# The second layer's first feed-forward and its full attention as one block by sequence

**Trace summary.** One profiled execution on the slowest core, in us unless ns is written; L12 is line 12 of the kernel. 1 busy time (PEld: TensorE's weight loads), 2 busy tenths in 40 slices (PEclk: granted clock), 3 DMA queues, 4 the chain that ended last, 5 costly groups with the idle time before them and its releaser, 6 DMA issues. The chain is left out here.

```text
span 2389.9 us, 40305 instructions
## 1 busy us (share of the span) xinstructions
PE 2117.3 (89%) x15567; PEld 1165.4 (49%) x15567; DVE 1547.4 (65%) x2995; ACT 1193.1 (50%) x2102; POOL 518.1 (22%) x836
## 2 busy tenths in 40 slices
PE   5988998796999898899699999989957957999999
PEld 3665665474666566445212222234535745455454
DVE  7986896656886897401888888641087778057650
ACT  4774773254774675321267877742133643242421
POOL 4331330213331331000544343100013110000000
PEclk8999999897999999999789999999988977999999
DMA  4000000001000000000211111000000110000000
GB/s 143 4 6 3 4 4 5 6 3 51 4 4 5 1 7 6 27 0 1 90 49 43 44 52 35 19 10 0 0 5 3 41 51 10 0 1 1 1 9 9
DMA packets 47681, 45.16 MB, mean 19 GB/s; under 512 B 33026, under 2 KB 37826, under 8 KB 46722
## 3 DMA queue, kind: packets, MB, share of 16 engines
q1 hardware_dynamic: 38386, 34.90, 4.8%
q0 software_dynamic: 9104, 7.68, 1.2%
HBM read 34.18 MB, written 4.46 MB: 16 GB/s over the span
## 5 line engine op out<-in xcount | busy, mean ns | idle before, releaser
L2306 DVE TENSOR_REDUCE fa_top<-psum 128x1 f32<-128x1024 f32 x256 | 299.4, 1217 | 48.7 <-PE psum L2205 48.7
L2282 ACT ACTIVATE fa_prob<-psum 128x512 f32<-128x512 f32 x512 | 275.2, 597 | 98.4 <-PE psum L2247 98.1
L758 POOL TENSOR_TENSOR turn_a<-turn_a,turn_b 128x1024 f32<-128x1024 f32 x64 | 151.1, 2361 | 286.2 <-DVE turn_b L976 286.2
L2173 POOL DMA_DIRECT2D area_a<-fa_parts_dram x240 | 133.1, 557 | 141.7 <-issue 141.4
L2247 PE MATMUL psum<-fa_stack_q,fa_stack_k 74*128 74x512 bf16 x512 | 159.2, 394 | 4.5 <-ACT fa_prob L2282 2.0
L775 PE MATMUL psum<-area_a,zt 128*128 128x512 f32 x256 | 135.7, 655 | 24.3 <-ACT k_t L907 14.3
L549 DVE TENSOR_TENSOR scaled<-psum,area_b 128x512 f32<-128x512 f32 x8 | 5.5, 691 | 213.1 <-PE psum L518 213.1
L2260 PE MATMUL psum<-fa_prob,fa_pair_v 128*32 128x512 f32 x1024 | 139.7, 618 | 0.0
L3597 PE MATMUL psum<-hidden_a,area_b 128*128 128x512 f32 x256 | 112.5, 592 | 0.0
L2203 PE MATMUL psum<-fa_stack_k,fa_stack_q 64*128 64x512 bf16 x256 | 88.1, 410 | 27.1 <-DVE fa_top L2306 19.9
L3597 PE MATMUL psum<-hidden_b,area_b 128*128 128x512 f32 x256 | 111.5, 592 | 0.0
(11 more groups left out here) (400 smaller groups left out, 4651.0 us busy)
## 6 DMA issues: line engine op xcount, KB each, us to landing
area_b<-in_L_ffn SPq DMA_DIRECT2D x2, 2888.0 KB, 9.4
fa_stack_q<-fa_parts_dram SPq DMA_DIRECT2D x144, 32.0 KB
fa_stack_k<-fa_parts_dram SPq DMA_DIRECT2D x144, 32.0 KB
area_a<-fa_parts_dram POOLq DMA_DIRECT2D x120, 32.0 KB, 2.3
fa_parts_dram<-fa_prob SPq DMA_DIRECT2D x12, 256.0 KB, 2.5
area_a<-in_L_ffn SPq DMA_DIRECT2D x1, 2482.0 KB, 18.2
moved_halves<-y SPq DMA_DIRECT2D x16, 127.0 KB
area_a<-fa_parts_dram POOLq DMA_DIRECT2D x120, 16.0 KB, 2.3
```

The source lines that it names most:

```text
L758: nc.gpsimd.tensor_tensor(turn_a[:], turn_a[:], turn_b[:], ALU.add).then_inc(rotary_sums.handle, 1)
L2173: pool.dma_start(to[at:at + D, :, :], parts_dram[b, which, pair[which]].rearrange("(h d) t -> d h t", d=D)[:, 2 * q:2 * q + 2, tokens]).th ...
L2282: nc.scalar.activation(prob[:, (2 * s + j) % RING, half * CHUNK:(half + 1) * CHUNK], slot_bank("scores", n), ACT.Exp, scale=float(D) ** -0 ...
L2306: nc.vector.tensor_reduce(top[:, g % 2, j, t:t + 1], psum[:, 2 * j:2 * j + 2, :].rearrange("p a n -> p (a n)"), AX.X, ALU.max, negate=True ...
```

**Starting point.**

| | us |
|---|---|
| three runs | 2387.69, 2388.55, 2384.38 |
| median | 2387.69 |
| the profiled execution | 2391.73 |
| its span | 2389.9 |
| its mean granted clock | 0.943 |

**Reference program.**

```
x = x + 0.5 * _L1_ffn_ref(_layernorm(x))
x = x + _L1_attn_ref(_layernorm(x))

def _L1_ffn_ref(x, ...):            # 128 -> 512 -> 512 -> 512 -> 128
    h = silu(x @ w1.T * s1) * (x @ w2.T * s2)
    h = gelu(h @ h1.T * t1)
    h = gelu(h @ h2.T * t2)
    return h @ w3.T * s3

def _L1_attn_ref(x, ...):           # 16 heads of 8
    q, k, v = heads(x @ wq.T + bq), heads(x @ wk.T + bk), heads(x @ wv.T + bv)
    q = q * cos + rotate_half(q) * sin
    k = k * cos + rotate_half(k) * sin
    attn = softmax(q @ k.T * 8 ** -0.5)
    return (attn @ v) @ wo.T + bo
```

**Change tried.** The two stages become one, `ffn_and_full_attention`. The feed-forward goes by sequence, in two passes of 16 groups over two chunks each (`TernaryPasses`); its hidden tensors use the upper halves of the stacks. The second pass (sequence 1) is laid between the first sequence's attention work: products of units 0 and 1 ahead of the groups, units 2 and 3 behind groups 0 and 1, values of chunks 0 and 1 behind groups 2 and 3, and from group 6 on the maxima of steps 0 to 18 (EARLY = 19), one behind each half group. The second sequence's turns, products and values go into the stream's steps 1 to 6 (LATE_TURNS, LATE_PRODUCTS, LATE_VALUES), its casts on ScalarE into steps 4 to 9 (LATE_HIGH, LATE_MIDDLE), its parts into two rotating buffers instead of one room for all. The high part of unit 6 waits until the queries of units 4 and 5 are stored. Maxima inside the stream begin at step 8. The inversion moves one step of maxima later, and its four multiplications go to GpSimd; the last pair's stay on VectorE. The weights of the attention are fetched by SyncE inside the block.

```diff
+class TernaryPasses:
...
+    def pe_group(self, pe, p, at, parts=slice(0, TF_PARTS)):
+        nc, M = self.core.nc, TF_PARTS
+        step, i, m = self.place(at)
+        name, source = (("h1", self.ha), ("h2", self.hb))[step]
+        n = p * self.groups + at
+        if parts.start == 0:
+            if m == 0 and step == 0:
+                pe.wait_ge(*self.gated.at((p * 2 + i + 1) * M))
+                if p and i == 0:
+                    pe.wait_ge(*self.added.at(p * 2))
+            elif m == 0:
+                pe.wait_ge(*self.acted.at(p * self.groups + (i + 1) * M))
+            if n >= 3:
+                pe.wait_ge(*self.acted.at(n - 2))
+        for e in range(parts.start, parts.stop):
+            last = nc.tensor.matmul(self.hid_bank(n), self.w(name)[:, e * TF_HID + m * P:e * TF_HID + (m + 1) * P], source[:, i, e, :],
+                                    start=(e == 0), stop=(e == M - 1), skip_group_check=True)
+        if parts.stop == M:
+            last.then_inc(self.hid.handle, 1)
...
+def ffn_and_full_attention(core, own):
...
-    STEPS, AHEAD, LAG, RING = PAIRS * T, T + 3, 2, 6
+    STEPS, AHEAD, EARLY, LAG, RING = PAIRS * T, T + 3, 2 * T + 3, 2, 6
...
-    norm = ChunkNorm(core, x, y, 1e-5, begun=NEXT_CHUNKS)
...
+    there = core.sem(f"weights_{'ab'[area]}_arrived")
+    norm = NormQueue(core, x, y, 1e-5, [0, 1, 2, 3, 0, 1, 2, 3])
...
+        ha, hb = (t[:, H // 2:H, :].rearrange("p h n -> p (h n)").bitcast(F32).rearrange("p (i m n) -> p i m n", i=2, m=TF_PARTS)
+                  for t in (stack_q, stack_k))
+        ffn = TernaryPasses(core, own, norm, (ha, hb, gate, scaled), range(BATCH))
...
+        LATE_TURNS, LATE_PRODUCTS, LATE_VALUES = {1: 6, 2: 7}, {2: 4, 3: 5, 4: 6, 5: 7}, {4: 2, 6: 3}
+        LATE_HIGH, LATE_MIDDLE = {4: 4, 5: 5, 6: 6, 8: 7}, {5: 4, 6: 5, 7: 6, 9: 7}
...
+        FIRST_MAXIMA = ffn.groups - 1 - (EARLY - 1) // 2
...
-        def dve_normalise(dve, g, link):
+        def normed_part(g, n):
             b, q = g // PER_SEQ, g % PER_SEQ
-            if g < PAIRS - 1:
-                dve.wait_ge(*turned_taken.at(g + 1))
-            else:
-                dve.wait_ge(*turned.at(g + 1))
+            out = y[:, b * T:(b + 1) * T, q * 2 * D:(q + 1) * 2 * D].rearrange("p (a s) (j d) -> p a s j d", a=2, j=2)
+            return out[:, n % 2, :, n // 2, :]
+
+        def dve_invert(dve, g):
+            dve.wait_ge(*turned_taken.at(g + 1))
             if g:
                 dve.wait_ge(*normed.at(g))
-            got = turned_sums[:] if g < PAIRS - 1 else by_token(turned_bank(g))
+            nc.vector.reciprocal(rec[:], turned_sums[:, :, :, D]).then_inc(inverted.handle, 1)
+
+        def pool_normalise(pool, g):
+            pool.wait_ge(*inverted.at(g + 1))
+            for n in range(4):
+                last = nc.gpsimd.tensor_tensor(normed_part(g, n), turned_sums[:, :, n, 0:D], rec[:, :, n:n + 1].to_broadcast([P, 4, D]),
+                                               ALU.mult)
+            last.then_inc(normed.handle, 1)
...
+                for u in range(3):
+                    third(u)
+                place_second(pool, 0, 0)
+                third(3)
+                place_second(pool, 0, 1)
...
+                    if g == 1:
+                        norm.pool_root(pool, 6)
+                        norm.pool_root(pool, 7)
+                        for u in range(4, len(UNITS)):
+                            third(u)
+                    if g >= 2:
+                        pool_normalise(pool, g - 2)
+                pool_normalise(pool, PAIRS - 2)
...
+                norm.pe_turn(pe, 0, psum[:, 2, :])
+                norm.pe_turn(pe, 1, psum[:, 3, :])
+                ffn.pe_up(pe, 0)
+                norm.pe_turn(pe, 2, psum[:, 7, :])
+                ffn.pe_up(pe, 1)
+                pe.wait_ge(*norm.taken.at(3))
+                norm.pe_turn(pe, 3, psum[:, 7, :])
+                for at in range(ffn.groups):
+                    ffn.pe_group(pe, 0, at)
+                ffn.pe_down(pe, 0)
+                ffn.pe_down(pe, 1)
+                ffn.pe_up(pe, 2)
+                norm.pe_turn(pe, 4, psum[:, 7, :])
+                ffn.pe_up(pe, 3)
+                pe.wait_ge(*norm.taken.at(5))
+                norm.pe_turn(pe, 5, psum[:, 7, :])
                 product(0)
                 product(1)
...
+                for at in range(ffn.groups):
+                    n = 2 * (at - FIRST_MAXIMA)
+                    ffn.pe_group(pe, 1, at, slice(0, 2))
+                    if n > 0:
+                        maxima(n - 1)
+                    ffn.pe_group(pe, 1, at, slice(2, 4))
+                    if n >= 0:
+                        maxima(n)
+                    if at < 2:
+                        product(2 + at)
+                    elif at < 4:
+                        value_product(at - 2)
+                ffn.pe_down(pe, 2)
+                ffn.pe_down(pe, 3)
...
-                    if s + AHEAD < STEPS:
-                        for _ in pe_max(pe, s + AHEAD):
-                            pass
+                    if EARLY <= s + AHEAD < STEPS:
+                        maxima(s + AHEAD)
...
+                    if s in LATE_TURNS:
+                        wait_for_slot(pe, "stream", LATE_TURNS[s])
+                        norm.pe_turn(pe, LATE_TURNS[s], slot_bank("stream", LATE_TURNS[s]))
+                    if s in LATE_PRODUCTS:
+                        product(LATE_PRODUCTS[s])
+                    if s in LATE_VALUES:
+                        value_product(LATE_VALUES[s])
...
                     act.wait_ge(*rotated.at(u + 1))
+                    if u == 6:
+                        act.wait_ge(*q_stored.at(48 + 96))
...
+                high_part(0)
+                middle_part(0)
+                for at in range(ffn.groups):
+                    ffn.act_gelu(act, 1, at)
+                    if 2 <= at < 4:
+                        take_values(at - 2)
+                    if at < 3:
+                        high_part(at + 1)
+                        middle_part(at + 1)
+                load_table(EXP_AND_LN)
...
+                    if s in LATE_VALUES:
+                        take_values(LATE_VALUES[s])
+                    if s in LATE_MIDDLE:
+                        middle_part(LATE_MIDDLE[s])
+                    if s in LATE_HIGH:
+                        high_part(LATE_HIGH[s])
...
+                units(range(4))
                 dve.wait_ge(*cleared.at(4))
+                for s in range(EARLY):
                     dve_max(dve, s, link)
-                    if s >= AHEAD + T + LAG + 2 and (s - AHEAD - LAG - 2) % T == 0:
-                        dve_normalise(dve, (s - AHEAD - LAG - 2) // T - 1, link)
+                ffn.dve_add(dve, 2)
+                dve.wait_ge(*ffn.added.at(3))
+                norm.dve_stats(dve, 6)
+                ffn.dve_add(dve, 3)
+                norm.dve_normalise(dve, 6)
+                dve.wait_ge(*ffn.added.at(4))
+                norm.dve_stats(dve, 7)
+                norm.dve_normalise(dve, 7)
+                units(range(4, 8))
+                for s in range(EARLY, STEPS):
+                    dve_max(dve, s, link)
+                    if s >= AHEAD + T + LAG + 3 and (s - AHEAD - LAG - 3) % T == 0:
+                        dve_invert(dve, (s - AHEAD - LAG - 3) // T - 1)
...
-          ("L1_ffn", ternary_ffn_and_next_chunks, 1), ("L1_attn", l1_attn, 0), ("L1_ffn", ternary_ffn_and_four_bit_weights, 1),
+          ("L1_ffn", ffn_and_full_attention, 1), ("L1_ffn", ternary_ffn_and_four_bit_weights, 1),
```

More of the change, by code:

```diff
@@ L2225, in l1_attn @@
                 taker_of.append((turned_taken, turns_sums(s) + 1))
+            if s in LATE_TURNS:
+                slot_of["stream", LATE_TURNS[s]] = len(taker_of)
+                taker_of.append((norm.taken, LATE_TURNS[s] + 1))
+            if s in LATE_VALUES:
+                slot_of["late values", LATE_VALUES[s]] = len(taker_of)
+                taker_of.append((v_taken, LATE_VALUES[s] + 1))
             if turns_out(s, 3) is not None:
@@ L2424, in value_product @@
                 def value_product(c):
-                    pe.wait_ge(*norm.taken.at(CHUNKS))
-                    if c >= 2:
-                        pe.wait_ge(*v_taken.at(c - 1))
+                    pe.wait_ge(*norm.taken.at(5 + c))
+                    if c < 2:
+                        pe.wait_ge(*cleared.at(1))
+                        pe.wait_ge(*norm.taken.at(6))
+                        wait(pe, v_taken, c)
+                    else:
+                        wait_for_slot(pe, "late values", c)
@@ L2504, in _ @@
[L2504 to L2510 removed]
+                                   value_bank(c).rearrange("p (m d) -> p m d", d=D)).then_inc(v_taken.handle, 1)
```

423 lines of the change are left out of this document (273 added, 150 removed).

**Outcome.** The kernel now needs 1.1% less time.

The changed kernel took 2363.4 us, the median of four runs (2353.4 to 2368.8), beside 2388.1 for the kernel before on the same chip: a ratio of 0.989, 95% interval 0.985 to 0.993. Five later runs gave 2360.9 and 0.988 (0.986 to 0.990). So 25 to 28 us less; predicted were 33.2 less, and 2355. The first median lies in the stated range (2342 to 2370) and 1.4 us above the forecast's own part of it (2348 to 2362), in the band of the rival "more given back"; the later one lies inside that part.

A forecast was written before the change was run, and what follows sets the result against it. Time was lost between feed-forward and stream, in low clock behind it and in a stall per pair; VectorE binds the maxima, TensorE the later stream. 39.3 - 14.4 + 8.3 = 33.2 us saved, about 2355; range 2342 to 2370.

The forecast's parts named there:

- more given back: Rival: late GpSimd, late first stacks or lasting half clock in the early stream; 10 to 15 us less saved, 2367; chance 0.18.
- Part 1: Second feed-forward pass takes in the products and 19 steps of maxima, so the stream starts earlier: 39.3 us saved.
- Part 2: Stream's steps 0 to 13 take over the second sequence's turns, products and values, with three new waits: costs 14.4 us.
- Part 3: End of each pair in the stream: multiplications to GpSimd, inversion one step later; 0.64 us a pair, 8.3 saved (5 to 13).
- 2.4 a step: Sign of being wrong: maxima inside the second feed-forward pass running slower than 2.4 us a step.
- step 6: Early stream: ScalarE waits for unit 5's stores before writing unit 6's high part, holding TensorE; 5.9 us.
- step 13: Early stream: TensorE waits for pair 3's second stacks, issued by GpSimd only behind its subtraction of unit 7; 2.4 us.
- step 9: Early stream: VectorE must split unit 7 before reading step 19's maxima, so TensorE's next maxima wait; 1.9 us.
- clock term: Early stream: the new stalls cost one to two steps at half rate; 2.7 us added.
- GpSimd doesn't relieve: Rival at pair ends: the rows block alone decides or TensorE's write is late otherwise; 5 us gain at most, 2358; within forecast's 0.66.
- More is hidden: Rival in the early stream: step 6's wait is short and the clock holds; 9 us more saved, 2346; chance 0.12.
- stayed for good: Slower rival: the low clock, once taken in step 7, stays; through three pairs the time would be 2418; chance 0.04.

The follow-up runs named there:

- long: The changed kernel's first profiled execution, code unaltered: the block took 572.4 us against 599.0 for the kernel before; steps 0 to 14 took 56.25.
- last yardstick: The changed kernel run again unaltered, for the third time: the block took 562.3 us, steps 0 to 14 took 53.08, the kernel 2353.7.
- halved reads: Changed kernel with VectorE reducing only 512 of each head's 1024 scores in the 19 early steps: the phase of maxima took 44.7 us instead of 46.98.
- halved Part 3: Changed kernel with the four multiplications back on VectorE, the inversion kept one step later: 22.11 us a pair; timed 2362.0, ratio 0.987.
- both edits: Changed kernel with pair 3's second stacks issued before the late subtractions and ScalarE waiting for unit 4's stores alone: 2351.7 us, ratio 0.985.

**Why the prediction came out as it did.**

Each term against two executions (block times; "long" is the first profile, "short" the last yardstick):

```
term                                predicted    long   short
stream starts earlier (part 1)          39.3     34.3    35.3
steps 0 to 13 longer (part 2)          -14.4    -12.8    -9.7
from step 14 to the next stage (3)       8.3      5.1    11.1
sum, the block                          33.2     26.6    36.7
stages ahead and behind                  0       -3.7     1.4
```

The sum of 33.2 lies between the two courses, and the timed 25 to 28 below it. It came so near partly by luck: Part 1's gain was priced 4 to 5 us too high and Part 2's cost 1.6 to 4.7 too high, and these two errors run against each other.

**The bounds and the order of the work: right.** The query product came 95.2 us behind the first up product (94 to 95 predicted), the maxima 130.5 (about 129), in the short course 1.0 earlier each, with no wait for a stack, and the low clock ahead of the stream went. No run undoes a piece of Part 1, so how its 34 to 35 us divide between the products and the maxima is not shown.

**Part 1's size: 4 to 5 us too much, and the step that failed is the rate of the maxima.** I priced the phase at 43.2 us, by VectorE's reads at 1.13 to 1.15 each, with TensorE's own work at 41.3. It took 47.0, which is 5.08 for two steps, slower than the 2.4 a step that I had named as a sign of being wrong. TensorE's sum lacked the cost of changing between the two kinds of work, 3.4 us (44.7, as the halved reads show), and the waits for reads stand on top of it with 2.3. The price of a read was right (two of them take 2.35 back to back), and VectorE is busy for only 43.3 of the 47.0 us. "VectorE binds" was wrong; TensorE does, and VectorE adds.

**Part 2: the waits were found, their sum and their clock not.** ScalarE's 4.0 us at step 6, TensorE's at step 13 and their causes are as written, and the total of 14.4 was near the long course's 12.8, though not the short one's 9.7. It came out so from parts that were off both ways: with both waits mended steps 0 to 13 take 48.3, where I had 46.8 (44.9, and 1.9 for step 9), and the waits with their clock add 4.8 or 6.8 (8.0 with steps 1 and 2), where I had 11.0 (5.9, 2.4 and 2.7). In the 48.3 stands the wait of step 9 with 1.5 (1.9 foreseen), and the half clock of step 10, which I had not. I also took the waits as apart; they are one chain, since the first alone makes the second long. And I let the clock term end with step 13: in the long course 4.0 us more are lost in steps 14 and 15, which stand in the third row of the terms. That one stall starts the next is what I had only as "three events must be short together".

**The clock.** From 1202 to 1210 the granted clock was 0.51 with TensorE busy 7.97 of 8.00 us, and such a stretch lasted 10.2 us in all: it ended in full activity, but not soon. My clock term of 2.7 went by the row and not by the rule I had weighed (the Trainium skill, TensorE: Matmul & The Clock Gate, "What's actually happening"), by which it would have been about nothing; the measurement speaks for the row. In the long course the term is larger than I took (4.0 us in steps 14 and 15 alone); that it is larger in the short one is not shown.

**Part 3: right in mechanism, its total partly by luck.** 13 times 0.64 were predicted; a pair gives 0.69 (0.34 by place, 0.35 by multiplication), but only 0.2 where x's transposes stand, so the part gives 6.9 us. The loosened wait of x's transposes, which I had not priced, gives 1.9; together 8.8, against 8.3 predicted. The table's 5.1 and 11.1 are not this alone. Steps 16 to 112 are 8.8 and 8.2 shorter than before; steps 14 and 15 are 3.0 longer in the long course and 1.0 shorter in the short one; and from step 112 on, where the executions differ by the length of their half clock, it is 0.7 longer and 1.9 shorter. GpSimd's four multiplications take 0.85 (some 1.3 estimated) and hide.

**The rivals.** "GpSimd doesn't relieve" fell with the halved Part 3, where the multiplications alone are worth 0.35 a pair. "The early stream gives more back" is the long course, in mechanism: half clock for longer and pair 3 late behind GpSimd's queue. "More is hidden" did not come in this kernel, where ScalarE's wait was the full 4.0 us; mending the store wait goes towards it (2355.9, and 2351.7 with both edits, against its 2346). The low clock never stayed for good; each fall ended after 10.2 us or less in the early stream.

**What to carry to other kernels.**

When two kinds of matrix products are interleaved to fill an engine, price each change between them from a run or leave a margin (here 0.19 to 0.25 us a run of maxima), and keep the runs as long as the reader's buffers allow. Before trusting a wait that counts several transfers on one semaphore, ask whose buffer the waiting write really needs: here one count too many cost 4 us of waiting, half clock, and the second stall. When a short stall stands in a full stream, add to it the half clock behind it, and ask what late work that clock pushes into the next stall.

**What the hardware showed that I had not expected.**

One kernel has two courses: the same 4.5 us wait came with 6.8 us at 1.2 GHz in one execution and 10.2 in another. A wait of 2.3 us in a full stream brought 10.2 us at half clock, one of 0.9 at the same place none. One wait of 3.75 us, twice in one execution (the changed kernel with x's wait set back), came with 3.4 us at half clock the first time and 10.2 the second. GpSimd's four multiplications of 32 elements a partition take 0.85 us where VectorE's take 0.50. VectorE's reads follow their size: two of 512 scores in 1.29 us, two of 1024 in 2.35.
